# Normalising stages with four buffers, and projection weights loaded in two parts

## The edit

The norm stage keeps four buffers of each intermediate (in SBUF, and eight PSUM banks), its loop over the groups is unrolled, and each engine's order is skewed: TensorE runs the means three groups ahead, ScalarE the squares two groups ahead. The logarithm is written to the buffer of rstd and the exponential taken in place. In the local stage `wp` is loaded in two parts with a semaphore each: the q/k columns after k_done of the cell's last unit, the v columns after v_done; TensorE waits for the second ahead of the v projection.

```diff
--- before.py
+++ after.py
@@ -96,42 +96,85 @@
 
 def norm_stage(nc, R, name, again=False):
 
+    BUF = 4
     with Stage(nc, name) as s:
-        xc, sq, lnv, rstd = (s.sb(n, [128, GT]) for n in ("xc", "sq", "lnv", "rstd"))
-        mean_ps, var_ps = s.ps("mean", [128, GT]), s.ps("var", [128, GT])
+        xc, sq, rstd = (s.sb(n, [128, BUF, GT]) for n in ("xc", "sq", "rstd"))
+        mean_ps, var_ps = s.ps("mean", [128, BUF, GT]), s.ps("var", [128, BUF, GT])
         mean_done, centred, squared, var_done, ln_done, rstd_done, normed = s.sems(
             "mean_done centred squared var_done ln_done rstd_done normed")
         block = s.block()
         x, xn = (R["xn"], R["xn"]) if again else (R["x"], R["xn"])
+        of = lambda g: slice(g * GT, (g + 1) * GT)
 
         @block.tensor
         def _(pe):
-            with pe.Fori(0, NG) as g:
-                pe.wait_ge(centred, START + g)
-                pe.matmul(mean_ps[:, :], R["mean_w"][:, :], x[:, at_group(g)], start=True, stop=True).then_inc(mean_done, 1)
+
+            def mean(g):
+                if g >= BUF:
+                    pe.wait_ge(centred, START + g - BUF + 1)
+                pe.matmul(mean_ps[:, g % BUF, :], R["mean_w"][:, :], x[:, of(g)], start=True, stop=True).then_inc(mean_done, 1)
+
+            def variance(g):
                 pe.wait_ge(squared, START + g + 1)
-                pe.matmul(var_ps[:, :], R["mean_w"][:, :], sq[:, :], start=True, stop=True).then_inc(var_done, 1)
+                if g >= BUF:
+                    pe.wait_ge(ln_done, START + g - BUF + 1)
+                pe.matmul(var_ps[:, g % BUF, :], R["mean_w"][:, :], sq[:, g % BUF, :], start=True, stop=True).then_inc(var_done, 1)
+
+            for g in range(3):
+                mean(g)
+            for g in range(NG):
+                variance(g)
+                if g + 3 < NG:
+                    mean(g + 3)
 
         @block.scalar
         def _(act):
             act.preload_act_table_set(LN_EXP)
-            with act.Fori(0, NG) as g:
+
+            def square(g):
                 act.wait_ge(centred, START + g + 1)
-                act.activation(sq[:, :], xc[:, :], ACT.Square).then_inc(squared, 1)
+                if g >= BUF:
+                    act.wait_ge(var_done, START + g - BUF + 1)
+                act.activation(sq[:, g % BUF, :], xc[:, g % BUF, :], ACT.Square).then_inc(squared, 1)
+
+            def log(g):
                 act.wait_ge(var_done, START + g + 1)
-                act.activation(lnv[:, :], var_ps[:, :], ACT.Ln, bias=R["eps"][:, :]).then_inc(ln_done, 1)
+                if g >= BUF:
+                    act.wait_ge(normed, START + g - BUF + 1)
+                act.activation(rstd[:, g % BUF, :], var_ps[:, g % BUF, :], ACT.Ln, bias=R["eps"][:, :]).then_inc(ln_done, 1)
+
+            def root(g):
                 act.wait_ge(ln_done, START + g + 1)
-                act.wait_ge(normed, START + g)
-                act.activation(rstd[:, :], lnv[:, :], ACT.Exp, scale=-0.5).then_inc(rstd_done, 1)
+                act.activation(rstd[:, g % BUF, :], rstd[:, g % BUF, :], ACT.Exp, scale=-0.5).then_inc(rstd_done, 1)
+
+            square(0)
+            square(1)
+            for g in range(NG):
+                log(g)
+                if g + 2 < NG:
+                    square(g + 2)
+                root(g)
 
         @block.vector
         def _(ve):
-            with ve.Fori(0, NG) as g:
+
+            def centre(g):
                 ve.wait_ge(mean_done, START + g + 1)
-                ve.wait_ge(normed, START + g)
-                ve.tensor_tensor(xc[:, :], x[:, at_group(g)], mean_ps[:, :], ALU.subtract).then_inc(centred, 1)
+                if g >= BUF:
+                    ve.wait_ge(normed, START + g - BUF + 1)
+                    ve.wait_ge(squared, START + g - BUF + 1)
+                ve.tensor_tensor(xc[:, g % BUF, :], x[:, of(g)], mean_ps[:, g % BUF, :], ALU.subtract).then_inc(centred, 1)
+
+            def normalise(g):
                 ve.wait_ge(rstd_done, START + g + 1)
-                ve.tensor_tensor(xn[:, at_group(g)], xc[:, :], rstd[:, :], ALU.mult).then_inc(normed, 1)
+                ve.tensor_tensor(xn[:, of(g)], xc[:, g % BUF, :], rstd[:, g % BUF, :], ALU.mult).then_inc(normed, 1)
+
+            for g in range(3):
+                centre(g)
+            for g in range(NG):
+                normalise(g)
+                if g + 3 < NG:
+                    centre(g + 3)
 
 
 
@@ -1231,7 +1274,7 @@
         ident, ident_bf = R["ident"], R["ident_bf"]
 
         sem = named(s, [
-            "loaded", "zeroed", "w_loaded", "wo_loaded", "mlp_w", "tab_ready", "xs_ready", "xv_ready", "q_done", "k_done",
+            "loaded", "zeroed", "w_loaded", "wv_loaded", "wo_loaded", "mlp_w", "tab_ready", "xs_ready", "xv_ready", "q_done", "k_done",
             "sqq_ready", "sqk_ready", "qm_ready", "km_ready", "qa_ready", "ka_ready", "ssq_done", "ln_ready", "rn_ready",
             "bc_done", "q_ready", "k_ready", "v_done", "v_ready", "vw_free", "vw_loaded", "values_begun", "copy_begun", "s_done", "max_ready",
             "sub_ready", "e_ready", "t_done", "et_ready", "pv_done", "rden_ready", "on_ready", "turn_done", "ot_ready", "wo_done",
@@ -1269,9 +1312,10 @@
             sp.dma_start(sel_b[:, :, :], W["sel_b"]).then_inc(sem["loaded"], 16)
             sp.dma_start(scales[:, :], W["scales"]).then_inc(sem["loaded"], 16)
 
-            def load_p(cell):
+            def load_p(cell, part, loaded):
                 off = sp.snap(cell * (128 * 768))
-                sp.dma_start(wp[:, :], W["wp"][bass.ds(off, 128 * 768)].rearrange("(p c) -> p c", p=128)).then_inc(sem["w_loaded"], 16)
+                cell_w = W["wp"][bass.ds(off, 128 * 768)].rearrange("(p c) -> p c", p=128)
+                sp.dma_start(wp[:, part], cell_w[:, part]).then_inc(loaded, 16)
 
             def lay_values(u):
                 until = sp.snap(START + u + 1)
@@ -1285,7 +1329,8 @@
                         sp.dma_start(vw[at + rows:at + rows + src.stop - src.start, w:16:step, :, :],
                                      vs[src, 0:4:4 // blocks, slot, :, :]).then_inc(sem["vw_loaded"], 16)
 
-            load_p(0)
+            load_p(0, slice(0, 512), sem["w_loaded"])
+            load_p(0, slice(512, 768), sem["wv_loaded"])
             with sp.Fori(0, DEPTH) as d:
                 off_m = sp.snap(d * (128 * WM))
                 sp.wait_ge(sem["out_added"], START + d * NG)
@@ -1298,10 +1343,13 @@
                     sp.dma_start(wo[:, :], W["wo"][bass.ds(off_o, 128 * 256)].rearrange("(p c) -> p c", p=128)).then_inc(sem["wo_loaded"], 16)
                     with sp.Fori(1, NG - 1) as g:
                         lay_values(first + g)
+                    sp.wait_ge(sem["k_done"], START + first + NG)
+                    load_p(d * NC + c + 1, slice(0, 512), sem["w_loaded"])
                     sp.wait_ge(sem["v_done"], START + first + NG)
-                    load_p(d * NC + c + 1)
+                    load_p(d * NC + c + 1, slice(512, 768), sem["wv_loaded"])
                     lay_values(first + NG - 1)
             sp.wait_ge(sem["w_loaded"], START + (DEPTH * NC + 1) * 16)
+            sp.wait_ge(sem["wv_loaded"], START + (DEPTH * NC + 1) * 16)
             sp.wait_ge(sem["wo_loaded"], START + DEPTH * NC * 16)
             sp.wait_ge(sem["mlp_w"], START + DEPTH * 16)
             sp.wait_ge(sem["loaded"], START + 64)
@@ -1436,6 +1484,7 @@
                     pe.wait_ge(sem["xv_ready"], START + u + 1)
                     if not b:
                         pe.wait_ge(sem["ln_ready"], START + u + 1)
+                    pe.wait_ge(sem["wv_loaded"], START + 16 * (d * NC + (0 if isinstance(m, int) else m >> 3) + 1))
                     project_v(u)
                     pe.wait_ge(sem["rn_ready"], START + u + 1)
                     if b:
```

## The computation

```python
x = L0_attn_x                                    # (16, 256, 128)
xn = _layernorm(x)                               # (x - mean) / sqrt(var + 1e-5)
x = x + _L0_attn_ref(xn, ...) + _L0_ffn_ref(xn, ...)
xn = _layernorm(x)
x = x + _L1_attn_ref(xn, ...) + _L1_ffn_ref(xn, ...)
xn = _layernorm(x)
x = x + _L2_attn_ref(xn, ...) + _L2_ffn_ref(xn, ...)
xn = _layernorm(x)
x = x + _L3_attn_ref(xn, ...) + _L3_ffn_ref(xn, ...)   # attn3 normalises once more

def _L1_ffn_ref(x, ...):                         # the local attention, DEPTH = 6
    for i in range(DEPTH):
        x = attn_layer(shift_tokens(x), Wqkv[i], ...) + x   # 16 heads of 64, windows of 32
        x = ffn_layer(shift_tokens(x), ...) + x
    return x
```

## Baseline

| what | value |
|---|---|
| time, median of 3 runs (lowest to highest) | 7590.15 us (7582.16 to 7602.56) |
| profiled execution: time, span of its core | 7588.69 us, 7586.7 us |
| granted TensorE clock, mean of the span | 0.906 of full speed |
| busy: PE, DVE, ACT, POOL | 84%, 54%, 41%, 18% |
| norm0: first weight load to end of last multiply | 13.05 to 58.85 us |
| norm3, norm3b: the same | 6494.95 to 6540.45 us, 6971.63 to 7017.40 us |
| 12.7 to 57.0 us (in norm0): PE busy, granted clock | 25.31 us, 0.81 |
| one group of a norm stage: centre, square, logarithm, exponential, multiply | 0.69, 0.63, 0.69, 0.63, 0.69 us |
| local stage: L1317, eight matmul records of one round, round at 2045.23 us | 3.70 us |
| local stage: L1322 (v projection) in the round ahead of a new cell | 2058.95 to 2060.84 us |
| load of `wo`, 128 KB: issue to landing | 2.0 us |

### One profiled run, no edit

How to read it: one execution, slowest core, us unless ns; L and a number is a source line. 1 busy time by engine, 2 the same in 40 slices (tenths; PEclk the granted TensorE clock), 3 DMA queues, 4 the chain that set the end, 5 groups by cost and what they waited for, 6 DMA issues and landing times. The chain is left out here.

```text
span 7586.7 us, 243512 instructions
## 1 busy us (share of the span) xinstructions
PE 6405.2 (84%) x103081; PEld 3733.4 (49%) x103082; DVE 4128.8 (54%) x6547; ACT 3136.6 (41%) x5611; POOL 1355.9 (18%) x1171
## 2 busy tenths in 40 slices
PE   7998898676998899799889988997998777698676
PEld 3444665224664566366546645663665232354222
DVE  3444111665664566366546646663665465344776
ACT  4554333453444444444434444444444354222333
POOL 1322000002331233033213312330332000000111
PEclk9999898788999999899999999998999778798777
DMA  0000000001221222022112212220221000000000
GB/s 25 0 0 0 23 0 0 12 10 40 63 61 29 54 62 63 21 61 63 45 36 61 63 27 55 62 64 19 60 61 44 5 0 6 17 0 0 8 0 11
DMA packets 485793, 233.66 MB, mean 31 GB/s; under 512 B 101240, under 2 KB 478592, under 8 KB 484872
## 3 DMA queue, kind: packets, MB, share of 16 engines
q1 hardware_dynamic: 485648, 231.48, 12.4%
HBM read 35.46 MB, written 4.19 MB: 5 GB/s over the span
## 5 line engine op out<-in xcount | busy, mean ns | idle before, releaser
L1651 DVE TENSOR_TENSOR ffn_mn<-ffn_s_ps,ffn_tab 128x1024 f32<-128x1024 f32 x768 | 887.9, 1217 | 271.5 <-ACT ffn_sq L1512 271.4
L1618 POOL TENSOR_TENSOR ffn_qr<-ffn_mn 128x512 f32<-128x512 f32 x384 | 479.3, 1270 | 2283.8 <-PE ffn_s_ps L1351 2246.1
L1317 PE MATMUL ffn_s_ps<-ffn_xs,ffn_wp 128*128 (+1 forms) x1536 | 763.7, 643 | 123.0 <-ACT ffn_xs L1499 62.2
L1518 ACT ACTIVATE ffn_ot<-ffn_st_ps 128x512 f32<-128x512 f32 x384 | 210.7, 595 | 1078.2 <-PE ffn_st_ps L1374 1078.0
L1351 PE MATMUL ffn_s_ps<-ffn_kr,ffn_qr 32*32 32x64 f32 x49152 | 600.6, 229 | 62.6 <-issue 62.6
L1351 PEld LDWEIGHTS ffn_s_ps<-ffn_kr,ffn_qr 32*32 32x32 f32 x49152 | 540.7, 104 | 131.4 <-issue 110.4
L409 ACT ACTIVATE attn_e<-attn_st_ps 128x512 f32<-128x512 f32 x768 | 416.8, 594 | 375.7 <-PE attn_st_ps L329 372.7
L1669 DVE TENSOR_REDUCE ffn_mx<-ffn_s_ps 128x16 f32<-128x1024 f32 x192 | 235.1, 1225 | 580.2 <-PE ffn_s_ps L1351 580.2
L1317 PEld LDWEIGHTS ffn_s_ps<-ffn_xs,ffn_wp 128*128 128x128 f32 x1536 | 295.7, 203 | 499.5 <-issue 462.6
L1512 ACT ACTIVATE ffn_sq<-ffn_s_ps 128x1024 f32<-128x1024 f32 x384 | 393.4, 1026 | 323.4 <-PE ffn_s_ps L1317 323.2
L1008 PE MATMUL ffn_h_ps<-ffn_xs,ffn_w 128*128 128x512 f32 x1024 | 485.3, 621 | 33.6 <-ACT ffn_xs L1049 25.1
(11 more groups left out here) (260 smaller groups left out, 11060.3 us busy)
## 6 DMA issues: line engine op xcount, KB each, us to landing
ffn_vw<-ffn_vs SPq DMA_DIRECT2D x1152, 130.0 KB
ffn_vw<-ffn_vs SPq DMA_DIRECT2D x384, 65.0 KB
ffn_vw<-ffn_vs SPq DMA_DIRECT2D x384, 32.5 KB
ffn_wp<-f_wp SPq DMA_DIRECT2D x25, 384.0 KB, 3.1
ffn_w<-f_w SPq DMA_DIRECT2D x3, 2048.0 KB
ffn_wm<-f_wm SPq DMA_DIRECT2D x6, 580.5 KB, 3.7
ffn_wo<-f_wo SPq DMA_DIRECT2D x24, 128.0 KB, 2.0
x_res<-x_t SPq DMA_DIRECT2D x1, 2048.0 KB
```

Source lines behind the costliest of these rows:

```text
L1317: mm = pe.matmul(s_ps[:, 2 * a + z, :], w_qk[:, a, z, :], xs[:, at_group(g)], start=True, stop=True)
L1618: add = pool.tensor_tensor(dst, two(mn[:, a, 0, z, :]), two(mn[:, a, 1, 1 - z, :]), ALU.add)
L1651: op = ve.tensor_tensor(both(mn[:, a, k, :, :]), both(s_ps[:, 2 * a:2 * a + 2, :]), tab[:, a, k, :, :].unsqueeze(2).to_broadcast([128, 2, ...
```

## Timing with the edit

New time over old: 0.9862, so faster.

| kernel | time, median (lowest to highest) | ratio to before, 95% interval |
|---|---|---|
| before | 7595.15 us (7582.16 to 7602.56) | |
| changed | 7488.74 us (7480.99 to 7494.49) | 0.9862 [0.9848, 0.9877] |

What follows compares the result with a forecast made beforehand. The prediction took PE as the longest engine in the new norm stages and weight waits as largely staying in local attention. 7590 - 95 (norm stages) - 10 (smaller load) = 7485 us, range 7445 to 7515.

Steps and rivals of the forecast that it cites:

- 95 us and 10 us of gain: Five norm stages to save 19 us each, 95 us; local attention's 18 weight waits to save 0.55 us each, 10 us.
- one buffer made each group a round trip: Norm stages: with one buffer, centring waits for the multiply of the group before; PE works 25.3 of 44.3 us.
- that TensorE would set the pace of the new norm stage: Norm stages: with four buffers PE is longest, two matmuls of 1.12 us a group; ACT 1.95 and DVE 1.38 us hidden.
- the norm stage's length: Each norm stage: 8.3 us half-clock matmuls, 13.4 full-clock, 2.7 tail, about 2 for unrolled code and hand-overs: 26.5 us.
- the allowance of 2 us for unrolled code: Each norm stage: about 2 us added to 24.4 us for unrolled code and hand-overs.
- that waiting for k_done in place of v_done gives nothing: Local attention: SyncE issues the q/k load behind the value copies, after the v projection ended, so dropping the v_done wait gains nothing.
- only the smaller size helped: Local attention: loading 256 KB instead of 384 KB takes 2.55 us instead of 3.1, 0.55 us less, 18 times.
- both costs, the wait and the slow matmuls behind it: Local attention: 18 weight waits, 57.6 us, and eight matmuls behind taking 6.64 us instead of 3.70; the rest stays.
- the local stage: Local attention stage: forecast to get 10 us shorter through the smaller first weight load.
- a term for unrolled code: Norm stages: about 2 us each with hand-overs; in the slower case code stalls, 36 us a stage; slower 0.02.

## Review

### Why the forecast of the total held, and three of its steps did not

The kernel became 106 us faster, 7595.15 to 7488.74 us, ratio 0.9862 [0.9848, 0.9877]; 7485 us was forecast. The cause is the four-buffer norm stage: alone it gave 101 us (7491.99 us), and the two-part load of the projection weights alone gave nothing that can be told from zero (7589.14 us, ratio 0.9995 [0.9985, 1.0005]). By the traces the five norm stages went from 249.0 to 131.1 us, 117.9 less, and the local attention stage from 4162.5 to 4174.3 us, 11.8 more. Forecast were 95 us and 10 us of gain. That the total came out within 4 us is luck: the first was sized 23 us too low, the second was 22 us off the other way, and the two errors cancel.

**Right: one buffer made each group a round trip, and four buffers remove it.** Before, VectorE could centre a group only after it had multiplied the group before. Norm0 went from 45.8 to 23.7 us; a group took 5.0 to 5.9 us there and takes 2.50 us now.

**Wrong: that TensorE would set the pace of the new norm stage.** The forecast had TensorE as the longest engine, at 2.24 us a group, with VectorE and ScalarE hidden. The pace is 2.50 us, set by a ring through two engines' program orders. ScalarE's exponential of group g releases VectorE's multiply of g. VectorE centres group g + 3 only after that, ScalarE squares g + 3, and its order puts the next exponential behind that square. No engine in the ring is full: in norm0 ScalarE is busy 15.4 of 23.7 us, VectorE 10.6. One execution of the changed kernel with VectorE's two steps swapped, the centring of g + 3 ahead of the multiply of g, shows it. The pace fell to 1.72 us and the five stages from 131.1 to 110.8 us, with TensorE then in front at 0.86 us a matmul. A sum of busy times for each engine does not find such a ring; the orders of the engines have to be followed across each other.

**Mis-sized: the norm stage's length, 26.5 us forecast, 23.7 measured.** Three terms moved it. A lone full-clock matmul shows as 1.12 us, and the sum used that, but in a row they start 0.86 us apart. The clock rose after three matmuls at half clock (1.6 to 1.8 us from start to start), not four at 2.07. And the allowance of 2 us for unrolled code was not needed inside the stage: every gap of TensorE behind its first matmul of norm0 ends on a square of ScalarE. The slower pace of the ring took back part of this. The saving was also larger than norm0, norm3 and norm3b of before (45.5 to 45.8 us each) let one expect, because norm1 and norm2 had run at a granted clock of 0.57 before: they gave 25.3 and 24.6 us, the others 22.4 to 23.0. With the old norm stage unchanged and a clock of 0.67 in norm2, in the run with the two-part load alone, norm2 took 49.5 us where it had taken 51.6.

**Right: that waiting for k_done in place of v_done gives nothing.** The change lets the q/k part of the weights be loaded once the cell's last keys are projected (k_done), no longer its last values (v_done). SyncE issues in order, and ten copies of a unit's values stand ahead of the load until after the v projection. The 18 waits of TensorE for the weights stayed, 2.85 us each where they were 3.2; only the smaller size helped, by 0.35 us a wait where 0.55 was forecast. Moving the load ahead of those ten copies, in the changed kernel, tests the reason. The waits disappeared (51.3 to 0 us) and the q/k projection's busy time fell from 755.6 to 730.2 us, since the eight matmuls behind a wait took 5.1 us on average (3.7 to 6.6) and now take 3.70. The kernel took 7403.56 us, 85 us less than the changed one. The forecast had named both costs, the wait and the slow matmuls behind it, and had been right to leave them in place.

**Wrong, by sign: the local stage.** It was to give 10 us and cost 11.8. Each figure is one execution, and two executions with the same code in this stage differed by 7.2 us, so the 10 us of gain are refuted and the size of the loss is rough. The two-part load is not what made it longer: with it alone the stage took 4164.8 us, with the new norm stage alone 4183.2. Part of the cause is where TensorE's instructions lie. In each of the six layers a gap of about 2 us cuts the 64 matmuls of the second half of the values in the third round, 13.0 us in all. It ends on nothing that the trace records, and sits at the same instruction in every layer. All four kernels traced with the new norm stage have it with 39 matmuls left, and neither of the two with the old norm stage as it was has it. Unrolling only TensorE's norm loop in the old kernel, same work in the same order, brought six such gaps with 35 matmuls left (13.3 us) and a local stage of 4176.0 us. So it is the place in the stream that brings the gaps there. That it lengthens the whole kernel is not shown: with this loop alone unrolled it took 7595.41 us, ratio 1.0009 [0.9998, 1.0019]. The forecast had a term for unrolled code, but put it where the code was unrolled and not behind it.

That the gaps are waits for instructions is an inference, though a close one. In the first layer of the changed kernel, in the third round, the gaps behind this one come after 39 pairs of weight load and matmul, eight more instructions and 84 pairs (254 in all), and then after 128 pairs (256). The profile's instruction transfers for one queue are about 16 KB each (1.95 MB in 119). The Trainium skill, in "Runtime: NRT & Kernel Launch", section "Instruction fetch mechanics", says that each engine's sequencer fetches its own instructions by DMA, in blocks of 16 KiB or 256 instructions. The trace agrees to within two instructions (254 and 256). The section also calls the cost of crossing a block "mostly hidden"; here the three gaps of this round, in runs of small matmuls (128 pairs in 1.57 us), are 2.08, 1.66 and 1.88 us, and the measurement decides.

**Not settled:** the sum of the local stage. All of TensorE's gaps there that nothing releases came to 77.1 us before and 97.4 in the changed kernel, 20.3 more; the gaps in the values are 11.2 of these, and gaps in the v projection, ahead of which the change puts one more wait, 7.6. Its other waits fell by 5.1 us and its busy time by 4.2. Of the 20.7 us that the new norm stage alone adds, the same gaps are 11.6, other waits 3.5 and busy time 4.4. Why the gaps in the v projection and the busy time moved was not followed. The 5 us by which the norm stages of the old kernel got shorter when only TensorE's loop was unrolled lie in norm1 and norm2 (49.6 and 48.7 us where they took 52.1 and 51.6), where the granted clock was 0.67 and 0.68 in place of 0.57; why it was higher is open.

### What to carry to other kernels

When one engine's loop is software pipelined, write down the order of every engine and follow each cycle that passes through two of them; swapping two lines of VectorE's order here took another 20 us off the 131 that the five stages take, by the trace of one execution. A load that waits for an earlier event starts earlier only if nothing stands ahead of it in its issuing engine's order: look at what that queue does just before, as the move ahead of ten copies (75 us in the local stage) shows. Code added early in a program can move stalls of stages thousands of microseconds later, so compare a changed kernel stage by stage, and read the gaps that end on nothing by their place in the instruction stream.

### What the runs showed of the hardware that was not expected

- TensorE stopped for 1.7 to 2.1 us at three places of a straight run of small matmuls, 254 and 256 instructions apart (the first of them, one in each layer, lasted 1.9 to 2.6 us in all kernels that had it), and the places moved when earlier code of the same engine changed length.
- A matmul of 512 f32 columns that stands alone shows as 1.12 us at full clock, in a row they start 0.86 us apart; ScalarE's activations of 512 columns, 0.61 to 0.69 us alone, started 0.52 us apart where their inputs were ready.
- After 2.7 to 3.4 us of waiting at a cell boundary, eight projection matmuls took 5.1 to 6.8 us at most boundaries where they take 3.70 at full clock; without the wait they took 3.70 us at all 18. A short wait's price lies in part behind it: in the changed kernel 51.3 us of waits and 25 us behind them.
